# Order of the z transposes, the expert choice and the idle products in the last stage of a small vision-transformer layer

## The chip, the cores and the metric

One Trainium2 chip, one of its cores. The metric is the device time of one execution in microseconds; the median of three runs is compared. One further execution was recorded by the hardware profiler, and every row below comes from it.

## What is computed

A patch embedding of 32 images (16 patches and one pad row that stands for 112 equal ones), a Nystrom attention with an iterated pseudo-inverse of a 128x128 matrix per head, and a mixture of eight small expert networks of which each token takes the two with the highest gate. Cut to what matters here:

```python
h = tok(x, W, b)                                # 32 x 16 tokens of 64
h = h + attn(layernorm(h), ...)                 # six rounds of the pseudo-inverse, then attn @ v
z = layernorm(h)
gate = z @ Wg + bg                              # 8 gates per token
mask = one_hot(top_k(gate, 2)).sum(-2)
hid = gelu(z @ W1[e] + b1[e])                   # for all 8 experts e, hidden 128
out = h + sum_e mask[:, e] * (hid[e] @ W2[e] + b2[e])
```

## The kernel before

The rows are cut into five tiles: four of 7 images (119 rows) and one of 4 (68 rows). All stages run over the five tiles, and the program of each engine is one queue written out by hand; an engine takes its next instruction only when the semaphores of that instruction have come. The rounds of the pseudo-inverse fill the time up to about 107 us of the span. What follows, "behind the rounds", is the part that the change touches. For each tile `t` it does this:

- `mix_out(t)` and `spread_mix(t)` (DVE, ACT; L825 to L844, L554) make the block-diagonal attention matrix; `attention(t)` (TensorE, L1253) multiplies it with the values into bank `B_ATT(t) = 2 + t % 2`; `attT_out(t)` (ACT) copies it out, and `turn_attention(t)` puts the result, added up and turned, beside it in the same bank at column 128.
- `attention_out(t)` (DVE, L866) adds the residual into `h2`, takes mean and variance and writes `powarg`. The power -1/2 of it is taken by GpSimd (POOL, L366) into `rstd`; then `normalise_h2(t)` (DVE, L876) writes the normalised `zn`. So DVE, POOL and DVE again lie in a row.
- `turn_z(t)` (TensorE, L1273) transposes `zn` into the bank `B_MISC`, `z_out(t)` (ACT, L610) copies it to `zT`, `gates(t)` (TensorE, L1280) multiplies it with the gate weights, again into `B_MISC`.
- `choose(t)` (DVE, L884 to L900) ranks the eight gates in six small operations and writes the 0/1 mask `pick`; `turn_picks(t)` (TensorE, L1302) transposes it into `B_MISC`; `pick_out(t)` (ACT, L587) copies it out twice, as `pickTb` and `pickT`; `picks(t)` (TensorE, L1307) spreads the masks over the hidden rows in two halves of four products each.
- `up(t)` (TensorE, L1289) is the first expert product of all eight experts, `gelu(t, half)` (ACT, L579) the activation, `pick_hidden(t, half)` (DVE, L902) multiplies it with the spread mask, `down(t)` (TensorE, L1319) is the second product, `ffnT_out(t)` (ACT) copies it out, `add_halves(t)` (TensorE) turns it back, and `result(t)` (DVE, L912) adds and hands it to the store.

`B_MISC` is used in turn by the turned z, the gates and the turned picks of all tiles. That is why `turn_z(t)` waits at L1275 until `pick_out(t-1)` has read both copies. A second set of waits ties the halves of `picks(t)` to DVE: half `n` of `picks(t)` may only overwrite its bank when `pick_hidden(t-1, n)` has read it (L1313).

`stream(n, b)` (L1084) issues `n` products of constants with 384 columns that nobody reads; they go to bank `b` and fill TensorE's waits. The loop over the tiles at the end of TensorE's queue (L1355 to L1378) issues four of them in front of `turn_picks(0)` and 3, 2, 2, 2 behind `turn_picks(0)` to `turn_picks(3)`, each time ahead of `turn_z(t + 1)`. In every turn of that loop the order is: `down(t-2)`, `up(t)`, `add_halves(t-2)`, `turn_picks(t)`, idle products, `turn_z(t+1)`, `picks(t)`, `gates(t+1)`.

Of the kernel before, what the change touches and what calls it, by code (L numbers as in the profile page):

```python
# [39 lines left out]
TILES = -(-IMAGES // PER_TILE)  # L40
D = 64
# [8 lines left out]
R = [ROWS * n for n in BLOCKS]  # L50
# [26 lines left out]
def vit_layer(nc, x_in, p128_in, p65_in, p119_in, b2_in, cst_in, out):  # L77
    with ExitStack() as ctx:
# [85 lines left out]
        zn = sb("zn", [RMAX, TILES, 2, D])  # L164
# [3 lines left out]
        zT = sb("zT", [128, TILES, RMAX])  # L168
# [15 lines left out]
        def bank(b, rows, cols):  # L184
            return ps[0:rows, b, 0:cols]
# [11 lines left out]
        def B_ATT(t): return 2 + t % 2  # L197
        def B_FFN(t): return 3 if t == TILES - 1 else 0
        AT_TURNED = 128
        B_MISC, B_UP, B_PICK = 1, 4, 6  # L200


# [167 lines left out]
        def _(act):  # L370
# [208 lines left out]
            def gelu(t, half):  # L579
                act.wait_ge(up_done, 2 * t + half + 1)  # L580
                if t >= 2 and half == 0:
                    act.wait_ge(hidm_ready, 2 * (t - 1))
                nc.scalar.activation(hid[:, t % 2, 4 * half:4 * half + 4, 0:R[t]],  # L583
                                     bank(B_UP + half, HIDDEN, 4 * R[t]).rearrange("p (e n) -> p e n", e=4),
                                     ACT.Gelu).then_inc(hid_ready, 1)

            def pick_out(t):  # L587
                p = t % 2
                act.wait_ge(pickT_done, t + 1)
                if t >= 2:  # L590
                    act.wait_ge(ffnT_done, t - 1)
                src = bank(B_MISC, EXPERTS, R[t])
                nc.scalar.copy(pickTb[0:EXPERTS, p, 0:R[t]], src).then_inc(pickT_ready, 1)
                nc.scalar.copy(pickT[0:EXPERTS, p, 0:R[t]], src).then_inc(pickT_ready, 1)
# [8 lines left out]
            def attT_out(t):  # L603
                p = t % 2
                act.wait_ge(attT_done, t + 1)
                if t >= 2:
                    act.wait_ge(att_done, t - 1)
                nc.scalar.copy(attT[:, p, 0:R[t]], bank(B_ATT(t), 2 * D, R[t])).then_inc(attT_ready, 1)

            def z_out(t):  # L610
                act.wait_ge(zt_done, t + 1)
                nc.scalar.copy(zT[:, t, 0:R[t]], bank(B_MISC, 2 * D, R[t])).then_inc(zT_ready, 1)

            attT_out(0)
            spread_mix(2)
# [4 lines left out]
            z_out(0)  # L620
            spread_mix(3)
            gelu(0, 0)
            pick_out(0)
            gelu(0, 1)
            z_out(1)
            gelu(1, 0)
            attT_out(3)
            pick_out(1)
            spread_mix(4)
            z_out(2)  # L630
            gelu(1, 1)
            ffnT_out(0)
            attT_out(4)
            for t in range(2, TILES):
                gelu(t, 0)
                pick_out(t)
                if t + 1 < TILES:
                    z_out(t + 1)
                gelu(t, 1)
                ffnT_out(t - 1)  # L640
            ffnT_out(TILES - 1)
# [2 lines left out]
        def _(dve):  # L644
# [180 lines left out]
            def mix_out(t):  # L825

                r = slice(0, R[t])
                if t == 0:
                    dve.wait_ge(toep_loaded, 32)
                dve.wait_ge(mix_done, t + 1)  # L830
                halves = bank(B_MIX(t), R[t], 2 * C).rearrange("p (s h c) -> p s h c", s=2, c=ROWS)
                stt(mix[r, t], halves[:, 0], 1.0 / S, toep[r], ALU.mult, ALU.add).then_inc(mix_half, 1)
                dve.wait_ge(mix_half, t + 1)
                stt(mix[r, t], halves[:, 1], 1.0 / S, mix[r, t], ALU.mult, ALU.add).then_inc(mix_ready, 1)
# [41 lines left out]
            def normalise_h2(t):  # L876
                r = slice(0, R[t])
                if t == 0:
                    dve.wait_ge(pool_setup, filled("zn"))
                dve.wait_ge(rstd2_ready, t + 1)  # L880
                ts(zn[r, t, :, 0:D - 1], h2[r, t, None, 0:D - 1].broadcast_to([R[t], 2, D - 1]), moments[r, t, 0:1], rstd[r, t, 0:1], ALU.subtract, ALU.mult
                   ).then_inc(zn_ready, 1)

            def choose(t):  # L884

                r = slice(0, R[t])
                shape = [R[t], EXPERTS, EXPERTS]
                dve.wait_ge(gate_done, t + 1)
                nc.vector.tensor_copy(gate[r, :], bank(B_MISC, R[t], EXPERTS)).then_inc(gate_read, 1)
                dve.wait_ge(gate_read, t + 1)  # L890
                other = gate[r, None, :].broadcast_to(shape)
                mine = gate[r, :, None].broadcast_to(shape)
                tied = ahead[r, 1]
                tt(ahead[r, 0], other, mine, ALU.is_gt).then_inc(choose_step, 1)
                own(tt(tied, other, mine, ALU.is_equal))
                own(tt(tied, tied, const("before", R[t]).rearrange("p (e j) -> p e j", e=EXPERTS), ALU.mult))
                dve.wait_ge(choose_step, t + 1)
                own(nc.vector.tensor_reduce(rank[r, :], ahead[r].rearrange("p k e j -> p e k j"),
                                            mybir.AxisListType.XY, ALU.add))
                ts(pick[r, t, :], rank[r, :], 2.0, None, ALU.is_lt).then_inc(pick_ready, 1)  # L900
# [19 lines left out]
            spread_x(4, total + 5)  # L920
            attention_out(1)
            mix_out(3)
            choose(0)
            normalise_h2(1)
            attention_out(2)
            spread_mix(3)
            choose(1)
            pick_hidden(0, 0)
            normalise_h2(2)
            mix_out(4)  # L930
            pick_hidden(0, 1)
            spread_mix(4)
            attention_out(3)
            choose(2)
            normalise_h2(3)
            pick_hidden(1, 0)
            result(0)
            pick_hidden(1, 1)
            attention_out(4)
            choose(3)  # L940
            normalise_h2(4)
            pick_hidden(2, 0)
            result(1)
            pick_hidden(2, 1)
            choose(4)
# [9 lines left out]
        def _(pe):  # L955
# [297 lines left out]
            def attention(t):  # L1253
                r = slice(0, R[t])
                pe.wait_ge(mixbd_ready, t + 1)
                pe.wait_ge(mixbd_act_ready, t + 1)
                if t >= 2:
                    pe.wait_ge(h2_read, t - 1)
                low, high = ps[0:D, B_ATT(t), 0:R[t]], ps[D:2 * D, B_ATT(t), 0:R[t]]
                for k in range(0, HEADS, 2):  # L1260
                    mm(low, v_of(t, k), mixbd[r, t, k, 0:R[t]], start=(k == 0), stop=(k == HEADS - 2))
                    last = mm(high, v_of(t, k + 1), mixbd[r, t, k + 1, 0:R[t]],
                              start=(k == 0), stop=(k == HEADS - 2))
                last.then_inc(attT_done, 1)
# [7 lines left out]

            def turn_z(t):  # L1273
                pe.wait_ge(zn_ready, t + 1)
                if t >= 1:  # L1275
                    pe.wait_ge(pickT_ready, 2 * t)
                nc.tensor.transpose(bank(B_MISC, 2 * D, R[t]), zn[0:R[t], t].rearrange("p s d -> p (s d)"),
                                    ident[0:R[t], 0:R[t]]).then_inc(zt_done, 1)

            def gates(t):  # L1280
                if t == 0:
                    pe.wait_ge(bias_loaded, 16)
                    pe.wait_ge(ffn_loaded, 16)
                    pe.wait_ge(wz_ready, 3)
                pe.wait_ge(zT_ready, t + 1)
                mm(bank(B_MISC, R[t], EXPERTS), zT[0:D, t, 0:R[t]], wz[0:D, 0:EXPERTS], start=True, stop=True
                   ).then_inc(gate_done, 1)

# [64 lines left out]
            for t in range(TILES):  # L1353
                if t >= 2:
                    down(t - 2)  # L1355
                if t == 2:
                    attention(4)
                up(t)
                if t == 0:
                    pe.wait_ge(h2_read, 2)  # L1360
                    stream(4, B_ATT(1))
                if t == 1:
                    attention(3)
                if t >= 2:
                    add_halves(t - 2)
                turn_picks(t)
                if t + 1 < TILES:
                    pe.wait_ge(h2_read, t + 2)
                    stream((3, 2, 2, 2)[t], B_ATT(t + 1))
                if t == 2:  # L1370
                    turn_attention(4)
                if t + 1 < TILES:
                    turn_z(t + 1)
                if t == 1:
                    turn_attention(3)
                picks(t)
                if t + 1 < TILES:
                    gates(t + 1)  # L1378
# [89 lines left out]
```

## Time and profile before

| | us |
|---|---|
| median of 3 runs | 141.62 |
| lowest and highest run | 140.82, 142.82 |
| the profiled execution, time | 141.91 |
| its span, first to last instruction | 139.9 |
| mean granted TensorE clock over the span | 0.976 |

| engine | busy us | share |
|---|---|---|
| TensorE (PE) | 129.3 | 92% |
| VectorE (DVE) | 116.6 | 83% |
| ScalarE (ACT) | 102.3 | 73% |
| GpSimd (POOL) | 18.8 | 13% |

The shares are means over stages with different limits, and TensorE's busy time has the idle products in it; the last 30 us have to be read from the timelines of the engines.

### The profile page before, as it was taken

The page shows a single profiled execution, that of the slowest core. Times are in us where ns is not written, and L with a number is a line of the kernel's source. Part 1 is how long each engine was busy: PE and PEld are TensorE (multiplying, and loading weights), DVE is VectorE, ACT ScalarE, POOL GpSimd, SP SyncE. Part 2 cuts the span into 40 slices and gives each one's busy share as a digit, 9 for nine tenths or more (in the row PEclk, how much of TensorE's full clock was granted, in tenths as well). Part 3 has the DMA queues.
Part 4 walks back from the last instruction along what each step waited for, and adds up shares of the span by engine and source line. Part 5 has one row for each costly group of instructions (what it writes and reads, how often), then busy time and mean ns, then how long its engine had stood idle before and what let it go on. Part 6 is the DMA issues. An engine that isn't in the chain of part 4 may idle for free.

```text
span 139.9 us, 7056 instructions
## 1 busy us (share of the span) xinstructions
PE 129.3 (92%) x3007; PEld 109.2 (78%) x3007; DVE 116.6 (83%) x314; ACT 102.3 (73%) x303; POOL 18.8 (13%) x44
## 2 busy tenths in 40 slices
PE   5998989989996999989899999999998999999983
PEld 2566857746544999989899999999996776688762
DVE  0167898779986999999899999999999988988651
ACT  1735565776877999998899999999987936633430
POOL 7347250840000000000000000000000132011000
PEclk9999996899999599999999999999999999999999
DMA  4997000000000000000000000000000000000000
GB/s 130 360 317 173 5 0 0 7 2 5 0 0 5 5 5 0 5 5 5 0 0 5 0 0 0 0 0 0 5 5 0 7 5 0 2 5 9 9 9 18
DMA packets 3364, 3.86 MB, mean 28 GB/s; under 512 B 1999, under 2 KB 2255, under 8 KB 3344
## 3 DMA queue, kind: packets, MB, share of 16 engines
q1 hardware_dynamic: 2914, 2.96, 7.1%
q10 hardware_dynamic: 430, 0.60, 1.4%
q8 instruction: 16, 0.26, 0.8%
q14 instruction: 4, 0.03, 0.1%
HBM read 3.43 MB, written 0.14 MB: 26 GB/s over the span
## 4 chain that ended last, share of the span: by engine, by line
PE 50%; DVE 35%; ACT 7%; issue 5%; POOL 0%; DVEq 0%; ACTq 0%; POOLq 0%
PE ps L1186 13%; DVE qbd L269 10%; DVE bd L269 9%; PE ps L983 4%; DVE x L788 4%; PE ps L1093 3%; DVE q L798 3%; PE ps L1295 3%; PE ps L1087 2%; DVE score L697 2%; PE ps L1316 2%; PE ps L1334 2%; ACT bd L425 2%; PE ps L1103 1%; PE ps L1171 1%
## 5 line engine op out<-in xcount | busy, mean ns | idle before, releaser
L425 ACT ACTIVATE bd<-x,cst 119x272 f16<-119x272 f16 (+1 forms) x63 | 30.6, 531 | 0.8 <-DVE x L788 0.5
L1186 PE MATMUL ps<-q,qbd 119*128 119x34 f16 (+1 forms) x960 | 29.3, 178 | 0.5 <-issue 0.5
L269 DVE TENSOR_TENSOR bd<-x,blocks 119x1360 f16<-119x1360 f16 (+1 forms) x35 | 29.3, 838 | 0.2
L1186 PEld LDWEIGHTS ps<-q,qbd 119*128 119x128 f16 (+1 forms) x960 | 27.6, 96 | 0.7 <-issue 0.7
L1186 PE MATMUL ps<-x,bd 119*128 119x34 f16 (+1 forms) x960 | 27.9, 180 | 0.0
L1186 PEld LDWEIGHTS ps<-x,bd 119*128 119x128 f16 (+1 forms) x960 | 27.4, 97 | 0.0
L425 ACT ACTIVATE qbd<-q,cst 119x272 f16<-119x272 f16 (+1 forms) x54 | 26.5, 538 | 0.0
L269 DVE TENSOR_TENSOR qbd<-q,blocks 119x1360 f16<-119x1360 f16 (+1 forms) x30 | 24.9, 833 | 0.0
L366 POOL TENSOR_TENSOR rstd<-powarg,exponent 119x1 f32<-119x1 f32 (+1 forms) x5 | 3.8, 753 | 94.1 <-DVE powarg L874 94.1
L1171 PE MATMUL ps<-units,times 119*128 119x170 f16 (+1 forms) x60 | 14.2, 237 | 0.3 <-issue 0.3
L1087 PE MATMUL ps<-times 128*128 128x384 f16 x49 | 10.8, 327 | 0.0
L1165 PE MATMUL ps<-x,times 119*128 119x136 f16 (+1 forms) x70 | 10.2, 228 | 0.0
L798 DVE SCALAR_TENSOR_TENSOR q<-ps,q 119x136 f16<-119x136 f32 (+1 forms) x30 | 8.4, 278 | 0.5 <-ACT q L523 0.4
L523 ACT ACTIVATE q<-ps 119x136 f16<-119x136 f32 (+1 forms) x30 | 8.0, 267 | 0.8 <-PE ps L1186 0.7
L788 DVE SCALAR_TENSOR_TENSOR x<-ps,x 119x136 f16<-119x136 f32 (+1 forms) x30 | 8.4, 279 | 0.2 <-ACT x L513 0.2
L513 ACT ACTIVATE x<-ps 119x136 f16<-119x136 f32 (+1 forms) x30 | 8.0, 266 | 0.6 <-PE ps L1186 0.6
L983 PEld LDWEIGHTS ps<-p,x_sb 128*119 128x119 f32 (+1 forms) x60 | 6.9, 195 | 1.7 <-DMA x_sb<-x_l_dram 1.4
L583 ACT ACTIVATE hid<-ps 128x476 f32<-128x476 f32 (+1 forms) x10 | 5.3, 529 | 3.9 <-PE ps L1297 2.4
L983 PE MATMUL ps<-p,x_sb 128*119 128x64 f32 (+1 forms) x60 | 7.4, 280 | 0.0
L675 DVE TENSOR_TENSOR h<-ps,p 119x64 f32<-119x64 f32 (+1 forms) x5 | 1.1, 217 | 7.2 <-PE ps L983 7.2
L1093 PE MATMUL ps<-xnT 128*128 128x256 f32 (+1 forms) x10 | 5.7, 678 | 1.5 <-POOL xnT L323 1.5
L697 DVE TENSOR_REDUCE score<-ps 119x136 f32<-119x952 f32 (+1 forms) x5 | 5.3, 1059 | 1.3 <-PE ps L1043 1.1
(146 smaller groups left out, 253.4 us busy)
## 6 DMA issues: line engine op xcount, KB each, us to landing
x_sb<-x_l_dram SPq DMA_DIRECT2D x4, 357.0 KB, 5.9
p<-p_dram SPq DMA_DIRECT2D x1, 320.0 KB, 7.0
cst<-cst_dram ACTq DMA_DIRECT2D x1, 303.5 KB, 4.0
p<-p_dram SPq DMA_DIRECT2D x1, 262.0 KB
p<-p_dram ACTq DMA_DIRECT2D x2, 128.5 KB, 6.2
p<-p_dram SPq DMA_DIRECT2D x1, 256.0 KB, 5.9
x_sb<-x_l_dram SPq DMA_DIRECT2D x1, 204.0 KB, 7.4
p<-p_dram SPq DMA_DIRECT2D x1, 192.0 KB, 2.6
```

The lines of the kernel that those rows point to most:

```text
L269: return engine_tt(dst[r, t, :, :, 0:n * ROWS].rearrange("p s h (g c) -> p (s h) g c", c=ROWS), src[r, t].rearrange("p s h c -> p (s h) c" ...
L425: last = nc.scalar.activation(dst[r, t, :, :, ROWS * g:ROWS * g + ROWS].rearrange("p s h c -> p (s h) c"), src[r, t].rearrange("p s h c -> ...
L513: nc.scalar.activation(x16[r, t, 0], ps[r, B_ITER(t), AT_SQUARE:AT_SQUARE + C].rearrange("p (h c) -> p h c", c=ROWS), ACT.Copy, scale=-0.2 ...
L697: own(nc.vector.tensor_reduce(score[r, p], ps[r, B_SCORE:B_SCORE + 4, :].rearrange("p b (c n) -> p (b c) n", c=2)[:, :, 0:R[t]].rearrange( ...
L788: stt(x16[r, t, 1], ps[r, B_ITER(t), AT_SQUARE:AT_SQUARE + C].rearrange("p (h c) -> p h c", c=ROWS), -0.25 / S, x16[r, t, 0], ALU.mult, AL ...
L798: stt(q16[r, t, 1], ps[r, B_ITER(t), AT_SQUARE:AT_SQUARE + C].rearrange("p (h c) -> p h c", c=ROWS), 1.0 / S, q16[r, t, 0], ALU.mult, ALU. ...
L983: last = mm(bank(B_EMB, R[t], D), x_tile(t, c), tokw[:, c, :], start=(c == 0), stop=(c == CHUNKS - 1))
L1087: mm(bank(b, 128, 3 * 128), times[:, 0, :], times[:, :, :].rearrange("p n c -> p (n c)"), start=True, stop=True)
L1093: mm(bank(B_IDLE, 128, cols), xnT[:, ALL_ROWS - 128:], xnT[:, ALL_ROWS - cols:], start=True, stop=True)
L1165: mm(ps[:, B_ITER(t), AT_SQUARE:AT_SQUARE + C], times[r, n, :], parts[r, t, i].rearrange("p h c -> p (h c)"), start=False, stop=False)
L1171: mm(ps[:, B_ITER(t), 0:C + 2 * ROWS], times[r, 0, :], units[r, n].rearrange("p h c -> p (h c)"), start=True, stop=False)
L1186: last = mm(out, spread_parts[r, t, i, k, :], parts[r, t, :, k, :], start=False, stop=(k == HEADS - 1 and i + j == 2))
```

## The change

The turned z of tiles 1 to 4 goes to the bank of its own attention instead of `B_MISC` (tile 0 stays), so `turn_z` no longer waits for `pick_out`; that wait moves to `gates`, which still writes `B_MISC`. `attention(3)` and `attention(4)` wait in turn until the turned z of the tile two before has been read out of their bank. On TensorE `turn_z(t+1)` goes in front of `turn_picks(t)`, and the nine idle products behind the four choices are dropped; the four ahead of the first choice stay. On DVE `normalise_h2(t+1)` goes in front of `choose(t)` for all tiles, and `pick_hidden(1, 0)` and `pick_hidden(2, 0)` go in front of `normalise_h2(3)` and `normalise_h2(4)`. On ACT `z_out(t+1)` goes in front of `pick_out(t)`.

```diff
         AT_TURNED = 128
+        def B_Z(t): return B_ATT(t) if t else B_MISC
...
             def z_out(t):
                 act.wait_ge(zt_done, t + 1)
-                nc.scalar.copy(zT[:, t, 0:R[t]], bank(B_MISC, 2 * D, R[t])).then_inc(zT_ready, 1)
+                nc.scalar.copy(zT[:, t, 0:R[t]], bank(B_Z(t), 2 * D, R[t])).then_inc(zT_ready, 1)
...
             gelu(0, 0)
+            z_out(1)
             pick_out(0)
             gelu(0, 1)
-            z_out(1)
             gelu(1, 0)
             attT_out(3)
+            z_out(2)
             pick_out(1)
             spread_mix(4)
-            z_out(2)
             gelu(1, 1)
             ffnT_out(0)
             attT_out(4)
             for t in range(2, TILES):
                 gelu(t, 0)
-                pick_out(t)
                 if t + 1 < TILES:
                     z_out(t + 1)
+                pick_out(t)
                 gelu(t, 1)
...
             mix_out(3)
+            normalise_h2(1)
             choose(0)
-            normalise_h2(1)
             attention_out(2)
             spread_mix(3)
+            normalise_h2(2)
             choose(1)
             pick_hidden(0, 0)
-            normalise_h2(2)
             mix_out(4)
             pick_hidden(0, 1)
             spread_mix(4)
             attention_out(3)
+            pick_hidden(1, 0)
+            normalise_h2(3)
             choose(2)
-            normalise_h2(3)
-            pick_hidden(1, 0)
             result(0)
             pick_hidden(1, 1)
             attention_out(4)
+            pick_hidden(2, 0)
+            normalise_h2(4)
             choose(3)
-            normalise_h2(4)
-            pick_hidden(2, 0)
             result(1)
...
                 if t >= 2:
                     pe.wait_ge(h2_read, t - 1)
+                if t >= 3:
+                    pe.wait_ge(zT_ready, t - 1)
...
             def turn_z(t):
                 pe.wait_ge(zn_ready, t + 1)
-                if t >= 1:
-                    pe.wait_ge(pickT_ready, 2 * t)
-                nc.tensor.transpose(bank(B_MISC, 2 * D, R[t]), zn[0:R[t], t].rearrange("p s d -> p (s d)"),
+                nc.tensor.transpose(bank(B_Z(t), 2 * D, R[t]), zn[0:R[t], t].rearrange("p s d -> p (s d)"),
...
                 pe.wait_ge(zT_ready, t + 1)
+                if t >= 1:
+                    pe.wait_ge(pickT_ready, 2 * t)
                 mm(bank(B_MISC, R[t], EXPERTS), zT[0:D, t, 0:R[t]], wz[0:D, 0:EXPERTS], start=True, stop=True
...
                 if t >= 2:
                     add_halves(t - 2)
+                if t + 1 < TILES:
+                    turn_z(t + 1)
                 turn_picks(t)
-                if t + 1 < TILES:
-                    pe.wait_ge(h2_read, t + 2)
-                    stream((3, 2, 2, 2)[t], B_ATT(t + 1))
                 if t == 2:
                     turn_attention(4)
-                if t + 1 < TILES:
-                    turn_z(t + 1)
                 if t == 1:
                     turn_attention(3)
                 picks(t)
```

## Rows read from the trace of the kernel before

**Rows 1.** Page, the chain that ended last, by engine.

```profile
PE 50%; DVE 35%; ACT 7%; issue 5%; POOL 0%; DVEq 0%; ACTq 0%; POOLq 0%
```

**Rows 2.** Timeline, TensorE: start us, us, engine, line, operation, operands, count, idle before.

```profile
116.27 0.27 PE L1304 MATMUL ps<-cst,pick 119*8 119x119 f32 x1
...
121.79 0.37 PE L1286 MATMUL ps<-wz,zT 64*119 64x8 f32 x2
...
126.56 0.37 PE L1286 MATMUL ps<-wz,zT 64*119 64x8 f32 x2
...
129.10 0.42 PE L1339 MATMUL ps<-twice,ffnT 128*119 128x64 f32 x2
129.36 0.27 PE L1304 MATMUL ps<-cst,pick 119*8 119x119 f32 x1
129.47 0.49 PE L1087 MATMUL ps<-times 128*128 128x384 f16 x2
130.21 0.25 PE L1277 MATMUL ps<-cst,zn 68*128 68x68 f32 x1 [0.25 <-ACT pickT L594]
130.33 0.59 PE L1316 MATMUL ps<-pickTb,onehot 128*128 128x119 bf16 x8
130.85 0.28 PE L1286 MATMUL ps<-wz,zT 64*68 64x8 f32 x2
```

**Rows 3.** Timeline of ACT around the third choice, same columns.

```profile
129.20 0.57 ACT L583 ACTIVATE hid<-ps 128x476 f32<-128x476 f32 x1 [0.80 <-PE ps L1297]
129.67 0.24 ACT L593 CAST pickTb<-ps 8x119 bf16<-8x119 f32 x1
129.82 0.24 ACT L594 COPY pickT<-ps 8x119 f32<-8x119 f32 x1
```

**Rows 4.** Timeline of DVE, 114 to 127 us, same columns.

```profile
114.88 0.15 DVE L889 COPY gate<-ps 119x8 f32<-119x8 f32 x1
...
116.04 0.17 DVE L900 TENSOR_SCALAR pick<-rank 119x8 f32<-119x8 f32 x1
116.12 0.34 DVE L881 TENSOR_SCALAR zn<-h,moments,rstd 119x126 f32<-119x126 f32 x1
116.37 0.21 DVE L871 TENSOR_TENSOR h<-base,ps 119x64 f32<-119x64 f32 x1
...
117.10 0.15 DVE L874 TENSOR_SCALAR powarg<-moments 119x1 f32<-119x1 f32 x1
117.17 0.72 DVE L842 TENSOR_TENSOR mixbd<-mix,cst 119x544 f32<-119x544 f32 x1
118.16 0.17 DVE L889 COPY gate<-ps 119x8 f32<-119x8 f32 x1 [0.28 <-PE ps L1286]
...
120.78 0.64 DVE L908 TENSOR_TENSOR hidm<-hid,ps 128x476 f32<-128x476 f32 x1
...
122.55 0.15 DVE L874 TENSOR_SCALAR powarg<-moments 119x1 f32<-119x1 f32 x1
...
125.41 0.64 DVE L908 TENSOR_TENSOR hidm<-hid,ps 128x476 f32<-128x476 f32 x1
```

**Rows 5.** Timeline of POOL: the powers of tiles 1, 2 and 3, same columns.

```profile
114.50 0.56 POOL L366 TENSOR_TENSOR rstd<-powarg,exponent 119x1 f32<-119x1 f32 x1 [1.83 <-DVE powarg L874]
117.33 0.96 POOL L366 TENSOR_TENSOR rstd<-powarg,exponent 119x1 f32<-119x1 f32 x1 [2.27 <-DVE powarg L874]
122.79 0.55 POOL L366 TENSOR_TENSOR rstd<-powarg,exponent 119x1 f32<-119x1 f32 x1 [4.50 <-DVE powarg L874]
```

**Rows 6.** Busy time by stretch: length, busy of each engine, PEclk, DMA share, GB/s.

```profile
18.00:22.00 4.00, 3.35 (x53) 1.85 (x50) 3.70 (x13) 2.59 (x10) 1.90 (x4) 1.00 0.00 0
22.00:26.00 4.00, 4.00 (x53) 3.24 (x52) 3.19 (x12) 2.60 (x6) 1.01 (x2) 0.57 0.02 4
...
112.00:134.00 22.00, 20.69 (x279) 16.69 (x277) 18.01 (x70) 10.19 (x36) 3.28 (x5) 1.00 0.02 5
134.00:139.90 5.90, 3.08 (x48) 2.45 (x48) 1.22 (x4) 0.86 (x4) 0.00 (x0) 1.00 0.07 16
```

## The prediction, made before the changed kernel ran

> **What bounds the kernel now.** I began with the chain of work that ended last: TensorE carries half of it and DVE a third [rows 1]. In order of time the chain lies mostly on DVE through the rounds and on TensorE behind them. So for everything behind the rounds I went on to the timelines of the engines, to ask in each turn of the loop what TensorE is really waiting for, since idle products hide its waits.
>
> TensorE's turn for tile 3 is the pattern of the late turns [rows 2]. Count from X, the start of `add_halves` at 129.10. `turn_picks` starts at X+0.26, two idle products at X+0.37, `turn_z` at X+1.11, `picks` at X+1.23, `gates(4)` at X+1.75. The idle products end at X+0.86, and then TensorE stood for 0.25 us until ACT had made the second copy of the picks, which began at 129.82 [rows 3]. The turn for tile 2 has the same distances, which puts its X at 126.56 - 1.75 = 124.81. From one `gates` to the next is 130.85 - 126.56 = 4.29 us.
>
> The turn for tile 1 is bounded elsewhere. The second half of `picks(1)` has to wait for `pick_hidden(0, 1)` on DVE, which starts at 120.78 and ends at 121.42 [rows 4], and `gates(2)` starts 0.37 us later at 121.79 [rows 2]. That 0.37 is one semaphore and four of the eight products. Before it, DVE has hardly a gap: from 114.88 to 120.78 its only idle time is the 0.28 ahead of `choose(1)` [rows 4]. So DVE sets the pace up to 121.8, TensorE from there to the end.
>
> **The change part by part. The idle products and TensorE's order.** Nine idle products go. Two of them take 0.49 us where one alone would take 0.33, so each costs 0.16 of the queue, 1.44 us for nine [rows 2]. That is not the gain, since they stood in a wait. What counts is when `picks` can start. With `turn_z` in the place of `turn_picks`, it starts at X+0.26; the next instruction followed 0.12 behind it at tile 3, so `turn_picks` starts at X+0.39, if the choice is there, and ends 0.27 later at X+0.66. On ACT the gelu starts at X+0.10 and frees the engine at X+0.57, where the copy of the picks began [rows 3]. Now `z_out` takes that place. Small copies follow each other 0.15 us apart [rows 3], so the first copy of the picks runs from X+0.72 to X+0.96. Allow 0.06 for the semaphore (DVE's pick was written at 116.04 + 0.17 = 116.21, `turn_picks(0)` started at 116.27 [rows 2, 4]): `picks` starts at X+1.02 and `gates` 0.52 later at X+1.54. But the second half of `picks` again waits for DVE: `pick_hidden(1, 1)` ran from 125.41 to 126.05, that is to X+1.24 [rows 4], behind `result`, which follows `add_halves` and does not move against X. Plus 0.37, `gates` starts at X+1.61. Gain 1.75 - 1.61 = 0.14 us in each of two turns, 0.28 in all, not 1.44. The last turn has neither `turn_z` nor idle products.
>
> **DVE, tiles 1 and 2.** Here the change adds waits. `normalise_h2(1)` now stands in front of `choose(0)`, and POOL's power for tile 1 ends at 114.50 + 0.56 = 115.06 [rows 5]. With 0.11 for the semaphore (the way from DVE to POOL took 0.08, from 117.25 to 117.33, and I add 0.03), DVE starts it at 115.17 instead of being at the gates at 114.88. `choose(0)` starts 0.25 behind that, at 115.42, and its pick is there 1.33 later at 116.75 (114.88 to 116.21 before [rows 4]). `attention_out(2)` starts at 116.66 instead of 116.37: 0.29 late. The normalise itself costs nothing, as it stood behind the choice before.
>
> `normalise_h2(2)` now follows `spread_mix(3)`. The power of tile 2 took 0.96 us and not 0.56, and ended at 118.29, 0.40 behind the end of the L842 operation that ran beside it (117.17 + 0.72 = 117.89) [rows 4, 5]. All of this moves by 0.29: the power ends at 118.58, DVE starts the normalise at 118.69 and `choose(1)` at 118.94 instead of 118.16. Its gates are there: DVE had them at 118.16 before. They follow `turn_picks(0)`, which is 0.54 late but loses three idle products (0.48) and `turn_z` (0.12) from behind it, so they come at about 118.1, and 0.5 of slack is left. From `choose(1)` to `pick_hidden(0, 1)` was 120.78 - 118.16 = 2.62 with the normalise in it, now 2.37. So `pick_hidden(0, 1)` starts at 121.31, 0.53 late, and `gates(2)` with it, at 122.32. This cost is real because TensorE's second half of `picks(1)` hangs on it; queued behind it are `gates(2)`, `down(0)` and all that follows.
>
> **DVE, tiles 3 and 4.** From `gates(2)` to X was 124.81 - 121.79 = 3.02 us, so X is now 125.34. The choice of tile 2 moves behind its neighbour's normalise. `powarg` ended at 122.70 [rows 4] and is now there at 123.23. The power then ends as before 0.64 later, at 123.87 [rows 5]. Nothing shows such a power beside a `pick_hidden`, so the upper bound is that it ends 0.40 behind it, as beside L842. DVE's next operation starts 0.07 after `powarg` does (117.10 to 117.17), at 122.55 + 0.07 + 0.53 = 123.15: 123.15 + 0.64 + 0.40 = 124.19. Add 0.11, 0.25 and 1.33: the pick is there between 125.56 and 125.88. `turn_picks(2)` wants to start at X+0.39 = 125.73; with the pick it starts between 125.73 and 125.94. `gates` lies 1.13 behind it if nothing else holds (0.27, 0.03, 0.25, 0.06, 0.52), at 127.07 at most, and X+1.61 is 126.95. So `gates(3)` is at 126.95 to 127.07, 0.39 to 0.51 later than before. I take the lower half, since the two operations differ in their operands and the plain power took 0.55 beside most DVE work.
>
> The Trainium skill, GPSIMD Engine Reference, section 1, says that GpSimd shares its SBUF interface with VectorE and contends with VectorE instructions that have two SBUF inputs. L842 has two, and the 0.96 beside it agrees; a `pick_hidden` reads one operand from PSUM, so by that rule the lower bound would hold, and the sum would come out 0.12 us lower than by the upper one.
>
> For tile 3, X follows `gates(3)` by 2.54 (129.10 - 126.56), at 129.49 to 129.61. Its choice comes out by the same count at 129.7 to 130.0, its `turn_picks` wants 129.88 to 130.00: at most 0.1 late. `gates(4)` = X+1.61 = 131.10 to 131.22 against 130.85. From there to the end nothing is changed and the chain is TensorE's, so the end moves with it: +0.25 to +0.37.
>
> **ACT and the new waits.** `z_out` in front of `pick_out` costs its 0.15, counted above. The new wait of `attention(3)` for `z_out(1)` costs nothing by the order of TensorE's queue: `gates(1)`, ahead of it, waited for the same copy. The same holds for `attention(4)`, `z_out(2)` and `gates(2)`. The wait moved to `gates` needs the second copy of the picks, which begins 0.15 behind the first and ends during `picks`. No DMA moves but the stores, which follow the results.
>
> **The sum.** DVE stalls +0.53, less 0.28 in two turns, plus up to 0.12 for the power: +0.3 us. Against the profiled execution that is 139.9 + 0.3 = 140.2 us of span, 141.91 + 0.3 = 142.2 us of time. That execution lies 0.29 above the median of 141.62, so the forecast for the median is 141.9.
>
> **The rivals.** (A) The stalls on POOL do not add up, because the powers end sooner than the spans on POOL say, and the early z pays. For it: DVE has a 0.28 gap ahead of `choose(1)` which the earlier z could close, and POOL's spans are rough. Then the first two stalls are nothing, 0.1 to 0.2 of that gap is won, and 0.28 in the late turns: about -0.45, 141.2. The utmost, if all nine idle products had stood in the way, is -1.44, 140.2.
>
> (B) TensorE's clock falls, the case on the other side. The granted clock is 1.00, the 2.4 GHz level, over the whole tail, with TensorE busy 20.69 of 22.00 us; it fell to a mean of 0.57 in the stretch from 22 to 26 us after one with 3.35 of 4.00 busy [rows 6]. Without nine products the busy time is 1.4 less, and gaps open ahead of `turn_picks` and `picks`. Against it: in the last 5.90 us only 3.08 are busy, without an idle product, and the clock stays at 1.00 [rows 6]. A mean of 0.57 over 4.00 us is 3.4 us at the lower level of 1.2 GHz; where TensorE carries the chain, as from 122 us on, half of that is lost, 1.7 us: 143.6. It decides when it happens twice in the tail: 141.9 + 3.4 = 145.3, slower by over 2%. The Trainium skill, TensorE: Matmul & The Clock Gate, Part 1, says that the slow clock is the default and that activity releases it, so it speaks against dropping idle work; the fall after 22 us agrees, the quiet last stretch does not need it.
>
> (C) The stalls are longer: POOL's power also takes 0.96 for tile 1 and again beside the `pick_hidden`s. DVE then loses 0.4 more at tile 1, all of which reaches `gates(2)`, and 0.1 to 0.2 later: 142.5.
>
> **How the numbers follow.** The forecast has 0.60, A 0.24, B 0.08 (half of it the double fall), C 0.08. The range runs from between A's two values, 140.8, to beyond C, 143.0, which leaves room for the spread that runs of this kernel have (140.82 to 142.82). Only B and the utmost of A lie outside. The forecast's own range is 141.5 to 142.5. About 2% is what a measurement of this kernel can tell from no change, 2.8 us: the utmost of A is half of that and gets 0.02 with a faster run of measurements, B's double fall and a bad draw 0.05, the rest, 0.93, is within 2%.
>
> **What would show it.** In the new profile: DVE idle of 0.2 to 0.3 ahead of L881 at about 115.1 and of 0.5 to 0.6 ahead of it at about 118.7, each put down to POOL; `gates(2)` half a microsecond late; then two turns with 1.6 instead of 1.75 us from `add_halves` to `gates`; no idle product behind 116.5; granted clock 1.00 throughout the tail. The forecast is wrong if `pick_hidden(0, 1)` does not start later than 121.1 (then A), if the clock row shows less than 1.00 behind 110 us (then B), or if another engine than DVE releases the second half of `picks(1)`.

## The result and the profile after

| | before | changed |
|---|---|---|
| median, 22 runs each, taken side by side | 142.72 us | 143.56 us |
| lowest, highest | 140.54, 152.29 us | 141.74, 152.22 us |
| ratio | | 1.0098, 95% interval 1.0052 to 1.0144 |
| profiled execution: time, span | 141.91, 139.9 us | 143.26, 140.8 us |
| time outside the span | 2.01 us | 2.46 us |
| mean granted clock | 0.976 | 0.976 |

The ratio, here and below, is taken over the executions within 1.5% of the fastest of their kernel, the medians over all executions. The changed kernel is slower by 0.5 to 1.4%, less than the 2% from which a kernel is called slower here. But its median lies above the range of 140.8 to 143.0 that was given, and the interval leaves out the forecast of +0.2%. The median of the kernel before also came out 1.1 us above the three runs shown earlier.

Of the 0.9 us by which the two spans differ, most had gone by before the stage that was changed. From here on "the last stage" runs from the start of the first `h2` operation of DVE (`attention_out(0)`) to the end of the last `result`. It began at 110.55 us before and begins at 111.33 now, and its length went from 27.51 to 27.64 us. The changed kernel's DVE, timeline (start us, us, engine, line, operation, operands, count, idle before):

```profile
115.06 0.15 DVE L875 TENSOR_SCALAR powarg<-moments 119x1 f32<-119x1 f32 x1
...
115.45 0.30 DVE L835 SCALAR_TENSOR_TENSOR mix<-ps,mix 119x136 f32<-119x136 f32 x1
115.88 0.34 DVE L882 TENSOR_SCALAR zn<-h,moments,rstd 119x126 f32<-119x126 f32 x1
116.14 0.16 DVE L890 COPY gate<-ps 119x8 f32<-119x8 f32 x1
...
117.39 0.21 DVE L872 TENSOR_TENSOR h<-base,ps 119x64 f32<-119x64 f32 x1
...
118.19 0.72 DVE L843 TENSOR_TENSOR mixbd<-mix,cst 119x544 f32<-119x544 f32 x1
119.34 0.35 DVE L882 TENSOR_SCALAR zn<-h,moments,rstd 119x126 f32<-119x126 f32 x1 [0.44 <-POOL rstd L367]
119.61 0.16 DVE L890 COPY gate<-ps 119x8 f32<-119x8 f32 x1
...
121.96 0.64 DVE L909 TENSOR_TENSOR hidm<-hid,ps 128x476 f32<-128x476 f32 x1
```

Its POOL:

```profile
115.29 0.56 POOL L367 TENSOR_TENSOR rstd<-powarg,exponent 119x1 f32<-119x1 f32 x1 [1.84 <-DVE powarg L875]
118.35 0.96 POOL L367 TENSOR_TENSOR rstd<-powarg,exponent 119x1 f32<-119x1 f32 x1 [2.50 <-DVE powarg L875]
123.96 0.55 POOL L367 TENSOR_TENSOR rstd<-powarg,exponent 119x1 f32<-119x1 f32 x1 [4.66 <-DVE powarg L875]
```

These answer to [rows 4, 5]. DVE now waits for the power in front of both normalises. The first wait was foreseen as an idle time of 0.2 to 0.3 us put down to POOL. The row has no such mark: L835 ends at 115.75, the power at 115.85, and the normalise starts at 115.88. By the table below `gates(1)` comes 0.21 us late. The second wait, 0.44 us, is put down to POOL by name. Its TensorE:

```profile
117.53 0.27 PE L1307 MATMUL ps<-cst,pick 119*8 119x119 f32 x1 [0.34 <-DVE pick L901]
...
122.65 0.39 PE L1319 MATMUL ps<-pickTb,onehot 128*128 128x119 bf16 x4 [0.46 <-DVE hidm L909]
122.97 0.37 PE L1289 MATMUL ps<-wz,zT 64*119 64x8 f32 x2
...
127.60 0.37 PE L1289 MATMUL ps<-wz,zT 64*119 64x8 f32 x2
...
130.14 0.42 PE L1342 MATMUL ps<-twice,ffnT 128*119 128x64 f32 x2
130.40 0.23 PE L1278 MATMUL ps<-cst,zn 68*128 68x68 f32 x1
130.47 0.27 PE L1307 MATMUL ps<-cst,pick 119*8 119x119 f32 x1
131.10 0.72 PE L1319 MATMUL ps<-pickTb,onehot 128*128 128x119 bf16 x8 [0.37 <-ACT pickTb L594]
131.75 0.28 PE L1289 MATMUL ps<-wz,zT 64*68 64x8 f32 x2
```

Against [rows 2], with the 0.78 us by which the stage starts later taken off: `gates(2)` 122.97 - 0.78 = 122.19, 0.40 later; `gates(3)` 0.26 later; `gates(4)` 130.97, 0.12 later. The second half of `picks(1)` was held by `hidm`, DVE's `pick_hidden(0, 1)`. From `add_halves` to `gates` the late turn takes 131.75 - 130.14 = 1.61 us instead of 1.75. The clock row of exactly the last stage of the changed kernel (length, busy of each engine, PEclk, DMA share, GB/s):

```profile
111.33:138.97 27.64, 24.18 (x344) 19.49 (x339) 20.82 (x79) 12.30 (x43) 3.77 (x5) 1.00 0.03 7
```

So the last stage accounts for 0.13 us. The question for the experiments was where the rest is, 0.7 us by the medians and 1.3 by the ratio.

### The profile page after: what moved, and what is told of

Its sections match the earlier page's. It is cut to its first block, busy times and chain, and to the rows that moved or that the text cites. A ratio compares the mean times of both kernels' runs of the same rounds, so it can differ in the third digit from the quotient of the medians.

```text
span 140.8 us, 7040 instructions
## 1 busy us (share of the span) xinstructions
PE 128.8 (92%) x2998; PEld 108.7 (77%) x2998; DVE 116.9 (83%) x314; ACT 102.2 (73%) x303; POOL 19.0 (13%) x44
## 4 chain that ended last, share of the span: by engine, by line
DVE 40%; PE 40%; ACT 6%; issue 6%; DMA 4%; POOL 2%; SPq 1%; DVEq 0%; ACTq 0%
PE ps L1187 13%; DVE qbd L270 10%; DVE bd L270 9%; DMA x_sb<-x_l_dram 4%; DVE x L789 4%; DVE q L799 3%; PE ps L984 3%; PE ps L1298 2%; DVE score L698 2%; POOL rstd L367 2%; PE ps L1319 2%; PE ps L1337 2%; PE ps L1172 2%; PE ps L1166 1%; PE ps L1104 1%
## 5 line engine op out<-in xcount | busy, mean ns | idle before, releaser
L1088 PE MATMUL ps<-times 128*128 128x384 f16 x40 | 8.7, 327 | 0.0
L602 ACT COPY ffnT<-ps 128x119 f32<-128x119 f32 (+1 forms) x5 | 1.3, 250 | 7.4 <-PE ps L1337 7.4
```

Source lines behind the costliest of these rows:

```text
L1088: mm(bank(b, 128, 3 * 128), times[:, 0, :], times[:, :, :].rearrange("p n c -> p (n c)"), start=True, stop=True)
```

## The experiments

One table for all profiles, since the pieces repeat. `gates(1)` to `gates(4)` are counted from the start of the last stage. "Last fetch" is when the last 16 KB of instructions (queue q8, kind "instruction") begins, against the end of the span; minus is ahead of it.

| kernel | last stage | gates 1, 2, 3, 4 | time less span | last fetch |
|---|---|---|---|---|
| before | 27.51 | 7.20, 11.24, 16.00, 20.30 | 2.01 | -2.4 |
| before_again | 27.52 | 7.21, 11.25, 16.02, 20.31 | 2.05 | -2.8 |
| dve_order | 27.91 | 7.69, 11.63, 16.40, 20.70 | 2.01 | -2.9 |
| changed kernel | 27.64 | 7.41, 11.63, 16.26, 20.42 | 2.46 | +1.8 |
| after_again | 27.64 | 7.41, 11.64, 16.27, 20.43 | 2.52 | +1.8 |
| after_third | 27.65 | 7.42, 11.64, 16.27, 20.43 | 3.02 | +1.8 |
| after_fourth | 27.64 | 7.41, 11.63, 16.26, 20.42 | 2.75 | +2.0 |
| no_idle | 27.52 | 7.20, 11.24, 16.01, 20.30 | 3.06 | +2.4 |
| rest_only | 27.42 | 7.38, 11.41, 16.04, 20.20 | 2.59 | +1.8 |
| after_same_length | 27.64 | 7.41, 11.63, 16.26, 20.42 | 2.02 | -2.7 |
| same_length_again | 27.64 | 7.41, 11.63, 16.27, 20.43 | 2.07 | -2.7 |
| after_pad3 | 27.64 | 7.41, 11.64, 16.27, 20.43 | 2.09 | -2.7 |
| no_idle_pad | 27.52 | 7.21, 11.25, 16.02, 20.31 | 2.17 | -2.5 |
| late_only | 27.25 | 7.21, 11.25, 15.88, 20.04 | 2.08 | -2.8 |
| late_swap | 27.06 | 7.21, 11.25, 15.81, 19.85 | 2.23 | +1.5 |
| swap_again | 27.07 | 7.21, 11.25, 15.82, 19.85 | 2.09 | -2.3 |
| swap_pad | 27.07 | 7.22, 11.25, 15.82, 19.85 | 2.01 | -2.4 |
| swap_pad_again | 27.06 | 7.21, 11.25, 15.81, 19.85 | 2.04 | -2.7 |

The same kernel gives the same last stage to 0.01 us, while whole times of one kernel spread over several us, and even medians of sets do: `before_again` had 142.39 us beside 143.41 for the same kernel. So the order is judged by the stage, the rest by the time. The texts of the first four expectations count the stage to the start of the last result and not to its end, 0.22 us less than the table.

**Parts of the change.** `no_idle`:

```diff
                 turn_picks(t)
-                if t + 1 < TILES:
-                    pe.wait_ge(h2_read, t + 2)
-                    stream((3, 2, 2, 2)[t], B_ATT(t + 1))
```

> The kernel before with its nine idle products behind the choices taken out and nothing else. Theory 1 (the loss is in the last stage: POOL's power makes DVE wait): the idle products stood in TensorE's waits for the second copy of the picks, so from attention_out(0) (the first h2 operation of DVE) to the last result it stays at 27.3 us, and the whole time is that of before within 0.2 us. Theory 2 (most of the loss is ahead of the last stage: TensorE's queue is shorter, so its code falls differently on the fetches of instructions, and TensorE has longer issue gaps in the rounds): the last stage stays at 27.3 us too, but the time rises by some 1 us, most of the 1.4 us of the whole change. Theory 3 (without idle products the granted clock falls in the last stage in some executions): a clock below 1.00 behind 110 us in the profile, or a lower mean clock.

Last stage 27.52 us, every `gates` where it was; time 1.0041 of before, interval 0.9982 to 1.0100. TensorE in its late turn:

```profile
129.31 0.42 PE L1339 MATMUL ps<-twice,ffnT 128*119 128x64 f32 x2
129.56 0.27 PE L1304 MATMUL ps<-cst,pick 119*8 119x119 f32 x1
130.41 0.25 PE L1277 MATMUL ps<-cst,zn 68*128 68x68 f32 x1 [0.58 <-ACT pickT L594]
130.53 0.59 PE L1316 MATMUL ps<-pickTb,onehot 128*128 128x119 bf16 x8
131.05 0.28 PE L1286 MATMUL ps<-wz,zT 64*68 64x8 f32 x2
```

The wait for the second copy of the picks is now 0.58 us instead of 0.25, and `turn_z` starts at X+1.10 (1.11 before). Nine products, 1.44 us of TensorE, were worth nothing in the stage.

`dve_order`, with the new order on DVE alone:

```diff
             mix_out(3)
+            normalise_h2(1)
             choose(0)
-            normalise_h2(1)
...
+            normalise_h2(2)
             choose(1)
```

> The kernel before with only the new order on DVE (normalise ahead of the choice, pick_hidden(1,0) and (2,0) ahead of it); TensorE, ACT and the idle products as before. Theory 1: DVE waits for POOL twice, gates(2) comes 0.4 us later as in the changed kernel, and since the late turns keep their old length the last stage takes 27.3 + 0.4 to 0.6 = 27.7 to 27.9 us; whole time +0.3 to +0.4%. Theory 2: TensorE's queue is as long as before, so there is no more than that. If the time rises by 1%, theory 2 is wrong.

27.69 us by that count, 27.91 in the table, and `gates(2)` 0.39 later, all of which stays to the end. Time 1.0043 (0.9988 to 1.0098). So DVE's waits for POOL cost 0.4 us of the stage, as theory 1 had it.

`rest_only`, the changed kernel with DVE's order of before:

> The changed kernel with DVE's old order: z turned in the attention's bank and ahead of the picks, z copied out first, no idle products. Theory 1: no wait of DVE for POOL, gates(2) as before or up to 0.1 us later, each late turn 0.14 us shorter: the last stage takes 27.0 to 27.1 us, and the whole time is 0.1 to 0.2% under that of before. Theory 2: the time rises by about 1 us all the same, to +0.6 to +0.8%.

27.20 by that count, 27.42 in the table: a gain of 0.09 us against before where 0.2 to 0.3 was expected. The late turns do give 0.13 and 0.14, but `gates(1)` is 0.18 later, which I had left out. TensorE:

```profile
118.97 0.32 PE L1278 MATMUL ps<-cst,zn 119*128 119x119 f32 x1 [0.21 <-DVE zn L882]
119.13 0.27 PE L1307 MATMUL ps<-cst,pick 119*8 119x119 f32 x1
119.87 0.58 PE L1319 MATMUL ps<-pickTb,onehot 128*128 128x119 bf16 x8 [0.48 <-ACT pickT L595]
```

`turn_z(1)` waits for its `zn`, which DVE now makes behind the choice, and `turn_picks(0)`, whose pick had been written at 118.66, waits behind it in the queue. The early z on TensorE needs the early normalise on DVE, and that one waits for POOL: for tiles 1 and 2 each order costs something. Time 1.0053 (1.0005 to 1.0101).

**The changed kernel again, and before against itself.**

> The changed kernel once more, beside the other three on the same chip, for the spans of single executions and a second profile. Theory 1: last stage 27.4 us again and the whole time near +0.1 to +0.3%. Theory 2: last stage 27.4 us again, the whole time near +1%, with the rest of it ahead of attention_out(0) or outside the span. Theory 3: in an execution with another phase of the clock, less than 1.00 granted behind 110 us.

The second profile is the first one again in the last stage. Six executions were timed and no ratio was taken. The clock was at other phases in this one and fell to 0.5 at 140.04 us, behind the last result at 138.69. In none of the 18 profiles is the clock below 1.00 between `attention_out(0)` and the last result. That is the end of theory 3.

> The kernel before itself, timed as if it were a changed one. The last stage (attention_out(0) to the last result) takes 27.5 us. If what is left of the whole time beyond the last stage (about 1 us of 1.4) belongs to the changed code, this control lies within 0.2% of before. If it comes with any kernel that is compared in this way or with the draw of executions, the control shows a plus of 0.3 to 0.6% as well, as no_idle did with a last stage of the old length.

0.9998 (0.9957 to 1.0040): the comparison itself has no lean of half a per cent.

**The late turns alone.** `late_only` changes TensorE and ACT for tiles 3 and 4 only:

```diff
+        def B_Z(t): return B_ATT(t) if t >= 3 else B_MISC
...
+                if 2 <= t < TILES - 1:
+                    turn_z(t + 1)
                 turn_picks(t)
...
-                if t + 1 < TILES:
+                if t < 2:
                     turn_z(t + 1)
```

> Only the late turns are changed: z of tiles 3 and 4 turned in the attention's bank, in front of the picks, and copied out first; DVE's order as before; no idle products. Theory 1: gates(1) and gates(2) as before, 7.2 and 11.24 us behind attention_out(0), gates(3) and gates(4) 0.14 and 0.28 us earlier than before, last stage 27.5 - 0.28 = 27.24 us. If the late gain is not additive, 27.4.

27.25 us where 27.24 was expected; `gates(3)` is 0.12 and `gates(4)` 0.26 earlier than in `before`, 0.14 and 0.27 earlier than in `before_again`. Time 1.0005 (0.9956 to 1.0053).

`late_swap` also puts DVE's second half ahead of the result:

```diff
-            result(0)
             pick_hidden(1, 1)
+            result(0)
...
-            result(1)
             pick_hidden(2, 1)
+            result(1)
```

> late_only with pick_hidden(1,1) ahead of result(0) and pick_hidden(2,1) ahead of result(1) on DVE. If the second half of picks was held by pick_hidden behind result, gates now follows add_halves by 1.54 and not 1.61 us in both turns: last stage 27.24 - 0.14 = 27.1 us. If the copy of the picks on ACT holds it, the last stage stays at 27.24 us.

27.06 us, and from `add_halves` to `gates` it is now 131.11 - 129.62 = 1.49 us, as its TensorE shows:

```profile
129.62 0.42 PE L1342 MATMUL ps<-twice,ffnT 128*119 128x64 f32 x2
129.88 0.23 PE L1278 MATMUL ps<-cst,zn 68*128 68x68 f32 x1
129.95 0.27 PE L1307 MATMUL ps<-cst,pick 119*8 119x119 f32 x1
130.58 0.60 PE L1319 MATMUL ps<-pickTb,onehot 128*128 128x119 bf16 x8 [0.36 <-ACT pickTb L594]
131.11 0.28 PE L1289 MATMUL ps<-wz,zT 64*68 64x8 f32 x2
```

So `pick_hidden` behind `result` did hold the second half of `picks`. What bounds the turn now is the first copy of the picks on ACT, which the row of L1319 names. Time 0.9974 (0.9936 to 1.0011).

> late_swap a second time, the version with the shortest last stage (27.06 us, 0.45 us less than before). If only the last stage counts, its whole time is 0.3% under before and 0.4% under the changed kernel.

The stage was the same, 27.07 us, but the time missed the expected -0.3%: 1.0012 (0.9945 to 1.0080), with 12 executions that spent 1.98 to 3.41 us outside the span.

**The rest of the time.** `after_same_length`:

```diff
             down(TILES - 1)
             add_halves(TILES - 1)
+            stream(9, B_MISC)
```

> The changed kernel with nine idle products put at the very end of TensorE's queue, behind the last add_halves, where 9 x 0.16 = 1.4 us of TensorE lies beside the last result and its store (2 us). TensorE's queue is then as long as before. Theory 2 (shorter queue, other fetches of instructions): the time falls back to +0.1% of before. Theory 1 (last stage only): last stage 27.64 us as in the changed kernel, the time the same as the changed kernel's.

1.0008 (0.9959 to 1.0057) with a last stage of 27.64 us. Set beside the changed kernel on one chip:

> The changed kernel again, against the version with nine idle products at the end of TensorE's queue on the same chip. Last stage 27.64 us. If the shorter queue costs about 1 us outside the last stage (theory 2), the whole time is +0.8 to +1.2% of before here and +0.1% for the other. If the plus of the first comparison beyond the 0.13 us of the last stage came with the draw of executions, both lie at 0.0 to +0.5% and do not differ.

> The changed kernel with nine idle products behind the last add_halves, second time. Last stage 27.64 us. Theory 2: about 1% faster than the changed kernel on the same chip; otherwise the two do not differ.

> The changed kernel once more in the same comparison, to see how far two sets of executions of one and the same kernel differ: under 0.3% between this and the set before if the sets can be trusted to that, up to 0.6% if they cannot.

The changed kernel: medians of 143.41 and 143.18 us, ratios 1.0014 (0.9969 to 1.0059) and 1.0094 (1.0042 to 1.0146). With nine more products at the end: 142.03 us, 0.9978 (0.9942 to 1.0015). The kernel that issues more work is 1.2 to 1.4 us faster in the median, 0.5 and 1.6 us by the ratios, with the same last stage. But the two sets of one and the same kernel differ by 0.8% in the ratio, more than the 0.6% that was allowed for, so the whole times alone are no proof. What tells the kernels apart is the time outside the span, which is known for each of these executions. In the changed kernel 50 of 52 executions have 2.22 us or more, in the kernel before 23 of 134 have 2.46 or more and the others at most 2.14, and in the kernels with idle products behind the last `add_halves` none of 73 has more than 2.17. DMA of the changed kernel in the 4 us behind the end of its span:

```profile
DMA packets 1, 0.02 MB, mean 4 GB/s; under 512 B 0, under 2 KB 0, under 8 KB 0
...
q8 instruction: 1, 0.02, 1.4%
```

The same stretch of the kernel before:

```profile
DMA packets 0, 0.00 MB, mean 0 GB/s; under 512 B 0, under 2 KB 0, under 8 KB 0
```

The changed kernel still fetches instructions when its last store is done, while the kernel before has done that fetch 2.4 us ahead of the end of its span, as the last `add_halves` begins. The fetch ahead of it lies 15.3 us before the end of the span in `before` and `dve_order`, and 12.2 to 12.3 in `no_idle` and the changed kernel: it moved when products left TensorE's queue and nothing else, so I take these for fetches of TensorE's instructions. Three more kernels put that to the test:

> no_idle (the kernel before without its nine idle products) with the nine put behind the last add_halves. In the profiles so far TensorE's last fetch of instructions (16 KB) begins 2.3 to 2.9 us before the end of the span in kernels whose TensorE queue has the old length, with 2.0 to 2.1 us between span and time, and 1.5 to 2.4 us after the end of the span in those with the short queue, with 2.2 to 3.1 us. If that fetch at the end is what the shorter queue costs, this kernel has its last fetch before the end of the span, 2.0 to 2.1 us outside the span, last stage 27.5 us, and a time within 0.2% of before, 0.5 us under no_idle. Otherwise 2.6 to 3.1 us outside the span.

Last stage 27.52 us, last fetch 2.5 us ahead of the end, 2.17 us outside the span against 3.06 in `no_idle`; time 0.9974 (0.9920 to 1.0028).

> The changed kernel with three idle products behind the last add_halves instead of nine. Last stage 27.64 us. If it is a limit in the number of instructions that is passed or not (and not a cost for each missing product), it is all or nothing: either 2.0 to 2.1 us outside the span or 2.5 to 3.0. A value between, 2.3, would speak against the fetch. The time is then that of the changed kernel or of the one with nine.

2.09 us outside the span and the last fetch 2.7 ahead of its end: three products do as much as nine, all or nothing. This kernel has 7046 instructions, ten fewer than the kernel before, so the old length of the queue is not needed. Time 0.9969 (0.9931 to 1.0007).

> late_swap with nine idle products behind the last add_halves: last stage 27.06 us as in late_swap and 2.0 to 2.1 us outside the span. Whole time 0.4 to 0.45 us under before, -0.3%; if the fetch at the end does not matter, the same as late_swap.

> swap_pad a second time in the same comparison, since one set of executions differs by some 0.5% from another: last stage 27.06 us, -0.3% against before.

0.9949 (0.9908 to 0.9989) and 0.9968 (0.9928 to 1.0009), medians 141.68 and 141.40 us against 142.76. Both sets lie below before, one clear of noise; the last stage is 0.45 us shorter. How much of the time is the stage's doing is not shown: `after_pad3` and `no_idle_pad`, whose stages are no shorter than before, came out at 0.9969 and 0.9974 in the same comparison.

One pair of runs shows that the length of TensorE's queue does not decide alone. `no_idle`, `late_only` and `late_swap` all have 7038 instructions, 18 fewer than before, and the programs of `late_only` and `late_swap` differ in two lines of DVE only. Yet `late_only` has its last fetch 2.8 us ahead of the end and at most 2.09 us outside the span in all 12 executions; in `late_swap` 8 of 12 have 2.23 or more, in `no_idle` 4 of 12 have 3.06 or more. What else decides where the last fetch falls is open.

## Why the prediction missed

**The bound and its places: held.** DVE sets the pace to `gates(2)`, and what lengthens it is its wait for POOL. `dve_order` shows it by itself (+0.39 us), and the named row is `hidm` in front of the second half of `picks(1)`.

**The size of DVE's stall: too large.** I put `gates(2)` 0.53 us late, and it was 0.40: 0.21 from the first wait where 0.29 was forecast, 0.19 from the second for 0.24. The mis-sized term is the 0.11 us from the end of the power to the normalise: POOL ended at 115.29 + 0.56 = 115.85 and DVE started at 115.88, so it was 0.03, and it came twice. 0.53 - 2 x 0.08 = 0.37.

**The power beside `pick_hidden`: the lower bound held.** It took 0.55 us and ended at 124.51, and the normalise started at 124.55. The Trainium skill, GPSIMD Engine Reference, section 1, puts the contention on VectorE instructions with two SBUF inputs; here the power took 0.96 beside L843, which has them, and 0.55 beside L909, which reads one operand from PSUM.

**The late turns: held.** 1.61 us from `add_halves` to `gates` was forecast and measured, and the reason given for the 0.07 that stayed (the second half waits for `pick_hidden`) was right, as `late_swap` showed; without that wait the turn took 1.49, not 1.54, since `picks` starts at X+0.96 and not at X+1.02. The idle products were no gain, as forecast. So the last stage came out at +0.13 us, where my sum said +0.25 to +0.37.

**What failed: the time outside the span, taken as the same 2.0 us for both kernels.** The sum added the +0.3 us of the span to the time, and "No DMA moves but the stores" left out the fetches of instructions. ("From there to the end nothing is changed" held inside the span: from `gates(4)` to the last result it is 7.22 us, 7.21 before.) In the 22 timed runs of the changed kernel the time outside the span is 2.16 to 3.02 us, 2.72 in the mean; in the 134 executions of the kernel before it is 2.07 in the mean. In the profiles with a last fetch ahead of the end of the span it is 2.01 to 2.17, in those with one behind it 2.23 to 3.06, with no overlap in 18. I had read in the diff that nine products and nine loads of weights leave TensorE's queue (two more waits come in, which makes 7040 instructions of 7056), and priced only their time on the engine. 0.13 + (2.72 - 2.07) = 0.78 us; the medians differ by 0.84. The ratio's 1.4 us has an interval of 0.7 to 2.1 and leaves 0.6 in the middle that no profile accounts for; two further sets of the changed kernel gave 0.2 and 1.3 us.

**The base.** The absolute forecast of 141.9 rested on a median of three runs that lay 1.10 us under that of 22, so the range, built around it, was also in the wrong place. Of the 1.66 us from 141.9 to 143.56 these 1.10 are the base; the other 0.56 are the 0.84 between the medians less the 0.28 that was forecast.

That idle products at the end of the queue take the extra time away is shown, by 73 executions against 52. That the shorter queue is enough to bring it is not: `late_only` has a shorter one without it. That the late fetch is the way in which the time is lost is argued from the pairing of the two in all 18 profiles; no run removed the fetch alone. `late_swap` sits on the edge: one profile has the fetch ahead of the end and one behind it, with 2.09 and 2.23 us.

**The rivals.** A (no stalls) fell with `dve_order`. B (the clock) fell with all profiles: the granted clock was 1.00, the 2.4 GHz level, through the last stage of each, and TensorE was still busy for 24.18 of 27.64 us in the changed kernel. The Trainium skill, TensorE: Matmul & The Clock Gate, Part 1, says that activity releases the throttle of the clock. The trace agrees: the engine stayed busy and the clock stayed up. C fell with the powers: 0.56 us for tile 1 and 0.55 beside `pick_hidden`.

## What to carry to other kernels

When a choice waits for its own engine, ask what an early normalise waits for: here a one-column power on POOL (0.55 us, 0.96 beside a two-operand operation of DVE) stood between two DVE operations, and only work placed between them hides it. Nine idle products in a wait cost nothing here, and taking them out gained nothing; but they are also instructions in the queue. After such a change look at where the last fetch of instructions falls against the end of the span before and after, and at the time outside the span. Take the stages of a trace, which repeat to 0.01 us, for what an order is worth, and the whole time over many runs for the rest.

## What was not expected of the hardware

In seven profiles a fetch of 16 KB of instructions began 1.5 to 2.4 us behind the end of the span and came with 0.1 to 1.0 us more time outside it. Three idle products (six instructions) behind the last useful one moved it to 2.7 us ahead of the end. The profiled executions reached the last stage anywhere from 109.6 to 113.6 us, though only what follows had been edited; that spread is thirty times the effect of the order. No run shows how much of it comes from the stretches at the lower clock in the rounds and how much from the inputs.
